# Jobs beside attention whole and alternating over two banks, rotary halves by transfers, five exponential buffers

**Profile.** How to read it: one execution, slowest core, us unless ns; L and a number is a source line. 1 busy time by engine, 2 the same in 40 slices (tenths; PEclk the granted TensorE clock), 3 DMA queues, 4 the chain that set the end, 5 groups by cost and what they waited for, 6 DMA issues and landing times.

```text
span 2271.4 us, 40520 instructions; the slowest of 8 cores (2263.2 to 2271.4 us)
## 1 busy us (share of the span) xinstructions
PE 1847.5 (81%) x10784; PEld 681.1 (30%) x10784; DVE 1412.1 (62%) x2208; ACT 1376.8 (61%) x1507; POOL 755.4 (33%) x632
## 2 busy tenths in 40 slices
PE   5998788899899887688878888787767766559998
PEld 2443333333233222222222222222222222224443
DVE  6677766666676667767666766655655664423444
ACT  2443577777667665667666876777867767650010
POOL 2654233355455444334333433333323310000000
PEclk9999899999999998889898998998988988879999
DMA  4444245665456465656455545545899898963564
GB/s 140 108 112 120 64 123 119 148 157 110 129 138 131 116 157 153 173 148 154 130 160 149 161 133 152 163 138 136 194 211 201 220 232 229 221 172 88 189 237 158
DMA packets 262606, 350.61 MB, mean 154 GB/s; under 512 B 109938, under 2 KB 175474, under 8 KB 260210
## 3 DMA queue, kind: packets, MB, share of 16 engines
q1 hardware_dynamic: 260802, 345.10, 58.3%
q10 hardware_dynamic: 1584, 2.92, 0.5%
HBM read 211.36 MB, written 136.45 MB: 153 GB/s over the span
## 4 chain that ended last, share of the span: by engine, by line
PE 43%; DVE 25%; DMA 12%; issue 10%; ACT 6%; SPq 2%; DVEq 1%; POOL 1%; ACTq 0%; POOLq 0%
PE JJ L812 10%; PE OO L796 7%; PE SC L1252 7%; PE JJ L428 6%; DMA rc<-arena 5%; ACT arena L870 4%; PE SC L772 4%; DMA rr_scr<-rc 4%; PE SC L644 4%; DVE arena L356 3%; DVE arena L372 3%; DVE arena L940 2%; DVE arena L939 2%; PE JJ L1268 1%; DVE arena L935 1%
## 5 line engine op out<-in xcount | busy, mean ns | idle before, releaser
L870 ACT ACTIVATE arena<-SC,nbias 128x1024 bf16<-128x1024 f32 x1024 | 1084.9, 1123 | 351.6 <-PE SC L774 226.8
L796 PE MATMUL OO<-arena 64*128 64x512 bf16 x4096 | 644.9, 398 | 74.3 <-DVE arena L880 71.7
L772 PE MATMUL SC<-arena 64*128 64x512 bf16 x1024 | 403.6, 396 | 117.7 <-ACT arena L870 109.0
L774 PE MATMUL SC<-arena 64*128 64x512 bf16 x1024 | 408.1, 400 | 0.0
L812 PE MATMUL JJ<-arena 128*128 128x512 bf16 x1536 | 401.8, 396 | 0.0
L428 PE MATMUL JJ<-arena 128*128 128x512 bf16 x768 | 218.3, 417 | 89.2 <-DVE nst L506 54.2
L796 PEld LDWEIGHTS OO<-arena 64*128 64x128 bf16 x4096 | 191.9, 97 | 286.5 <-issue 201.8
L449 POOL TENSOR_TENSOR arena<-arena 128x512 bf16<-128x512 bf16 x96 | 106.1, 1105 | 466.1 <-ACT arena L440 460.6
L772 PEld LDWEIGHTS SC<-arena 64*128 64x128 bf16 x1024 | 97.9, 96 | 443.0 <-issue 401.5
L1008 POOL TENSOR_TENSOR arena<-arena 64x512 bf16<-64x512 f32 x64 | 85.0, 1328 | 359.2 <-DMA arena<-rr_scr 347.2
L812 PEld LDWEIGHTS JJ<-arena 128*128 128x128 bf16 x1536 | 130.5, 100 | 243.2 <-issue 135.8
(11 more groups left out here) (112 smaller groups left out, 1975.8 us busy)
## 6 DMA issues: line engine op xcount, KB each, us to landing
ug_scr<-arena SPq DMA_DIRECT2D x192, 256.0 KB, 4.6
arena<-ug_scr SPq DMA_DIRECT2D x96, 512.0 KB, 7.0
t_scr<-arena SPq DMA_DIRECT2D x96, 512.0 KB, 7.6
arena<-wug SPq DMA_DIRECT2D x48, 512.0 KB, 5.2
arena<-t_scr SPq DMA_DIRECT2D x48, 512.0 KB, 8.7
arena<-t_scr SPq DMA_DIRECT2D x16, 1536.0 KB, 7.8
arena<-tab SPq DMA_DIRECT2D x56, 256.0 KB, 4.2
v_scr<-arena SPq DMA_DIRECT2D x64, 192.0 KB, 2.1
```

The lines of the kernel that those rows point to most:

```text
L772: PE.matmul(sc[:, 0:512], kk[0:64, hd, s * 128:(s + 1) * 128], qd[0:64, :], start=True, stop=True, tile_position=(0, 0))
L774: PE.matmul(sc[:, 512:1024], kk[64:128, hd, s * 128:(s + 1) * 128], qd[64:128, :], start=True, stop=True, tile_position=(64, 0)).then_inc( ...
L796: mm = PE.matmul(acc, vt[r:r + 64, ch, 64 * hd:64 * hd + 128], pt[r:r + 64, u * 512:(u + 1) * 512], start=(s == 0 and u == 0), stop=(s == ...
L870: AC.activation(P[n % 3], SC[n % 2], AF.Exp, bias=nbias[:, h % 4:h % 4 + 1], scale=0.125).then_inc(a_exp, 1)
```

**Old kernel.**

| what | before |
|---|---|
| measured time, median | 2297.29 us |
| span of the profiled execution (slowest of 8 cores) | 2271.4 us |
| busy: PE, ACT, DVE, POOL | 1847.5, 1376.8, 1412.1, 755.4 us |
| exponential L870, x1024 | 1123 ns each |
| evacuation of a product L851, x192 | 600 ns each |
| product matmul L812, x1536 | 396 ns each, as shown |
| mean granted TensorE clock, the 8 cores | 0.927 to 0.934 |
| DMA | 345.10 MB on the main queue, 58.3% |

**Reference program.**

```python
# x: (4, 4096, 1024) bf16; 16 heads of 64; FFN 1024 -> 3072 -> 1024
xn = layernorm(x)
q, k, v = xn @ Wq.T + bq, xn @ Wk.T + bk, xn @ Wv.T + bv   # split in heads
q, k = q*cos + rotate_half(q)*sin, k*cos + rotate_half(k)*sin
s = softmax(q @ k.T / 8) @ v @ Wo.T + bo
# FFN with fake quantisation (act_qdq: 16-bit grid from the tensor's maximum,
# lpbq_dequant: 4-bit weights in blocks of 32)
xa = act_qdq(xn)
up, gate = act_qdq(xa @ lpbq_dequant(w_up).T), act_qdq(xa @ lpbq_dequant(w_gate).T)
gate = act_qdq(gate * u16_grid(sigmoid(gate)))
g = silu(act_qdq(gate * up) @ lpbq_dequant(w_down).T)
y = x + s * g
```

**Patch.** Every job is now whole (8 matmuls in one iteration), and products, projections and norms stand in one list, sorted by step, that takes J0 and J1 in turn: job k waits until what reads job k-2 is done. The norm comes 9 steps after its projection. In an iteration the order is scores, values, job. The rotation matmul and the VectorE product out of its bank are gone: four transfers of 32 partitions each copy the projected tile KB with its halves of a head swapped into KX, GpSimd multiplies it by a sine table that now has the sign, and adds as before. In attention VectorE instead of ScalarE adds the bias and makes KB. There are five P buffers, and the values of a block's first steps start two steps later than before and catch up, two a step. The evacuation of a product comes 3 steps after it. In the front stage the bias of V is added by a 128-row matmul instead of a 1-row one.

```diff
-    return 17 + 3 * j if j < 96 else 305 + 4 * (j - 96)
-
-
-def ug_half(j):
-    return ug_step(j) + (0 if j < 96 else 2)
+    return 17 + 3 * j if j < 96 else 305 + (j - 96) * 385 // 96
 
 
 STEP_UG = dict((ug_step(j), j) for j in range(NUG))
-STEP_UGH = dict((ug_half(j), j) for j in range(NUG))
+
+
+NORM_LAG = 9
+JOBS = sorted([(ug_step(j), 1, j) for j in range(NUG)] + [(task_step(q), 2, q) for q in range(NFT, NTASK)]
+              + [(task_step(q) + NORM_LAG, 0, q) for q in range(NFT, NTASK)])
+JOB_NO = dict((job[1:], k) for k, job in enumerate(JOBS))
+JOBS_AT = {}
+for k_, job_ in enumerate(JOBS):
+    JOBS_AT.setdefault(job_[0], []).append(k_)
+
+
+V_LAG = 2
+EV_LAG = 3
+NPB = 5
+
+
+def v_step(n):
+
+    b, j = divmod(n, 16)
+    return max(n + 1, 16 * b + 1 + V_LAG + j // 2) if b else n + 1
+
+
+VALUES_AT = {}
+for n_ in range(NSTEP):
+    VALUES_AT.setdefault(v_step(n_), []).append(n_)
...
-    P = [carve(oP + k * 2048, BF16, 1024) for k in range(3)]
+    P = [carve(oP + k * 2048, BF16, 1024) for k in range(3)] + [carve(oEX + 2048 + k * 2048, BF16, 1024) for k in range(2)]
...
-    def kq_banks(q):
+    def job_bank(k):
+        return J0 if k % 2 == 0 else J1
+
+    def kq_bank(q):
         if q < NFT:
-            return (J0 if q % 2 == 0 else J1), OLO, OHI
-        return J1, J1, J1
+            return J0 if q % 2 == 0 else J1
+        return job_bank(JOB_NO[2, q])
+
+    def norm_bank(q):
+        return OHI if q < NFT else job_bank(JOB_NO[0, q])
+
+    def wait_kb(eng, q):
+        if q < NFT:
+            eng.wait_ge(a_kb, q + 1)
+        else:
+            eng.wait_ge(d_kb, q - NFT + 1)
+
+    def pe_wait_bank(k):
+
+        if k < 2:
+            PE.wait_ge(a_kb, NFT)
+            return
+        kind, i = JOBS[k - 2][1:]
+        if kind == 0:
+            PE.wait_ge(d_nr, i + 1)
+        elif kind == 1:
+            PE.wait_ge(a_ev, i + 1)
+        else:
+            PE.wait_ge(d_kb, i - NFT + 1)
...
     def act_kb(q):
         p, T, isq, g = TASKS[q]
         AC.wait_ge(pe_kq, q + 1)
-        if q >= 2:
-            AC.wait_ge(p_sq, q - 1)
-            AC.wait_ge(p_t1, q - 1)
-            AC.wait_ge(pe_rot, q - 1)
-        AC.activation(KB[q % 2], kq_banks(q)[0], AF.Identity,
+        wait_kb_free(AC, q)
+        AC.activation(KB[q % 2], kq_bank(q), AF.Identity,
                       bias=bkq[:, isq * PAIRS + p:isq * PAIRS + p + 1]).then_inc(a_kb, 1)
+
+    def dv_kb(q):
+        p, T, isq, g = TASKS[q]
+        DV.wait_ge(pe_kq, q + 1)
+        wait_kb_free(DV, q)
+        DV.tensor_scalar(KB[q % 2], kq_bank(q), bkq[:, isq * PAIRS + p:isq * PAIRS + p + 1], None,
+                         ALU.add).then_inc(d_kb, 1)
...
+    def sp_kx(q):
+
+        wait_kb(SY, q)
+        if q >= 2:
+            SY.wait_ge(p_t2, q - 1)
+        for r in range(4):
+            SY.dma_start(KX[q % 2][32 * r:32 * r + 32, :], KB[q % 2][32 * (r ^ 1):32 * (r ^ 1) + 32, :]).then_inc(
+                ld_kx[q % 2], 16)
+
+    def pl_t2(q):
+        g = TASKS[q][3]
+        PL.wait_ge(ld_kx[q % 2], NKX * 16 * (q // 2 + 1))
+        PL.wait_ge(ld_tab[g % 2], 16 * (g // 2 + 1))
+        if q >= 1:
+            PL.wait_ge(p_add, q)
+        PL.tensor_tensor(T2B, KX[q % 2], TAB[g % 2][:, 1, :], ALU.mult).then_inc(p_t2, 1)
...
-    def pe_rotate(q):
-        PE.wait_ge(a_kb, q + 1)
-        if q < NFT and q >= 1:
-            PE.wait_ge(d_t2, q)
-        PE.matmul(kq_banks(q)[1], R_sb, KB[q % 2], start=True, stop=True).then_inc(pe_rot, 1)
-
     def pe_norm(q):
         PE.wait_ge(p_sq, q + 1)
-        if q >= 1:
+        if q < NFT and q >= 1:
             PE.wait_ge(d_nr, q)
-        if q >= NFT:
-            PE.wait_ge(d_t2, q + 1)
-        bank = kq_banks(q)[2]
+        bank = norm_bank(q)
         for i in range(4):
             mm = PE.matmul(bank[:, 2 * i:2 * i + 2], SQB[:, i * 128:(i + 1) * 128], one2_sb, start=True, stop=True)
         mm.then_inc(pe_nrm, 1)
-
-    def dv_rope(q):
-        g = TASKS[q][3]
-        DV.wait_ge(pe_rot, q + 1)
-        DV.wait_ge(ld_tab[g % 2], 16 * (g // 2 + 1))
-        if q >= 1:
-            DV.wait_ge(p_add, q)
-        DV.tensor_tensor(T2B, kq_banks(q)[1], TAB[g % 2][:, 1, :], ALU.mult).then_inc(d_t2, 1)
 
     def dv_nred(q):
         p, T, isq, g = TASKS[q]
         DV.wait_ge(pe_nrm, q + 1)
         new = bst[:, 12:14]
...
-            PE.matmul(VP[j % 2], ONE[0:1, :], BVB[0:1, hf * 512:(hf + 1) * 512], start=False, stop=True).then_inc(pe_v, 1)
+            PE.matmul(VP[j % 2], IDT[:, 0:1].broadcast_to((128, 128)), BVB[:, hf * 512:(hf + 1) * 512],
+                      start=False, stop=True).then_inc(pe_v, 1)
...
-            vt, pt = VT[p % 2], P[n % 3]
+            vt, pt = VT[p % 2], P[n % NPB]
...
         for n in range(-1, NSTEP + 1):
             if n + 1 < NSTEP:
                 scores(n + 1)
-            if n in STEP_UGH and STEP_UGH[n] >= 96:
-                product(STEP_UGH[n], 1)
-            if n - 2 in STEP_TASK:
-                pe_proj(STEP_TASK[n - 2], 1)
-            if n - 5 in STEP_TASK:
-                pe_rotate(STEP_TASK[n - 5])
-            if n - 8 in STEP_TASK:
-                pe_norm(STEP_TASK[n - 8])
-
-            if n >= 18 and (n - 2) % 16 == 0:
-                values(n - 2)
-            if n >= 1 and (n < 16 or (n - 1) % 16 != 0):
-                values(n - 1)
-            if n in STEP_UG:
-                product(STEP_UG[n], 0)
-                if STEP_UG[n] < 96:
-                    product(STEP_UG[n], 1)
-            if n in STEP_TASK:
-                pe_proj(STEP_TASK[n], 0)
+            for m in VALUES_AT.get(n, ()):
+                values(m)
+            for k in JOBS_AT.get(n, ()):
+                pe_wait_bank(k)
+                kind, i = JOBS[k][1:]
+                if kind == 0:
+                    pe_norm(i)
+                elif kind == 1:
+                    product(i)
+                else:
+                    pe_proj(i)
...
-            AC.activation(EV[k], J0, AF.Copy).then_inc(a_ev, 1)
+            AC.activation(EV[k], job_bank(JOB_NO[1, j]), AF.Copy).then_inc(a_ev, 1)
...
-            if n - 2 in STEP_UGH:
-                evac(STEP_UGH[n - 2])
-            if n - 4 in STEP_TASK:
-                act_kb(STEP_TASK[n - 4])
+            if n - EV_LAG in STEP_UG:
+                evac(STEP_UG[n - EV_LAG])
...
-            if n >= 3:
-                AC.wait_ge(pe_pv, n - 2)
-            AC.activation(P[n % 3], SC[n % 2], AF.Exp, bias=nbias[:, h % 4:h % 4 + 1],
+            if n >= NPB:
+                AC.wait_ge(pe_pv, n - NPB + 1)
+            AC.activation(P[n % NPB], SC[n % 2], AF.Exp, bias=nbias[:, h % 4:h % 4 + 1],
                           scale=0.125).then_inc(a_exp, 1)
...
-            b, r = divmod(n - 17, 16)
+            b, r = divmod(n - 18, 16)
...
-            if n - 7 in STEP_TASK:
-                dv_rope(STEP_TASK[n - 7])
-            if n - 9 in STEP_TASK:
-                dv_nred(STEP_TASK[n - 9])
-            if n - 10 in STEP_TASK and (STEP_TASK[n - 10] - NFT) % 12 == 11:
-                dv_bias(2 + (STEP_TASK[n - 10] - NFT) // 12)
-            if n - 4 in STEP_UGH:
-                ug_max(STEP_UGH[n - 4])
-            if n == ug_half(95) + 5:
+            if n - 3 in STEP_TASK:
+                dv_kb(STEP_TASK[n - 3])
+            if n - NORM_LAG - 2 in STEP_TASK:
+                dv_nred(STEP_TASK[n - NORM_LAG - 2])
+            if n - NORM_LAG - 3 in STEP_TASK and (STEP_TASK[n - NORM_LAG - 3] - NFT) % 12 == 11:
+                dv_bias(2 + (STEP_TASK[n - NORM_LAG - 3] - NFT) // 12)
+            if n - EV_LAG - 2 in STEP_UG:
+                ug_max(STEP_UG[n - EV_LAG - 2])
...
             if n - 8 in STEP_TASK:
                 after(n, "add")
+                pl_t2(STEP_TASK[n - 8])
                 pl_add(STEP_TASK[n - 8])
...
+            if n - 5 in STEP_TASK:
+                sp_kx(STEP_TASK[n - 5])
+            if n - 12 in STEP_TASK and TASKS[STEP_TASK[n - 12]][2]:
+                sp_q_store(STEP_TASK[n - 12])
+            if n - EV_LAG - 2 in STEP_UG:
+                ev_store(STEP_UG[n - EV_LAG - 2])
```

More of the change, by code:

```diff
@@ L30 @@
 EPS_LN = 1e-5
+NKX = 4
 C_RNE = float(np.float32(1.5 * 2.0 ** 23))
@@ L152, in build_core @@
 def build_core():
-    nc = bass.Bass("TRN2", target_bir_lowering=False, num_devices=8)
+    nc = bass.Bass("TRN2", target_bir_lowering=False, num_devices=8, dynamic_dma_scratch_size=1024)
     PE, DV, AC, PL, SY = nc.tensor, nc.vector, nc.scalar, nc.gpsimd, nc.sync
@@ L178, in build_core @@
     rr_scr = dscr("rr_scr", [NBLK, 512], F32)
[L180 to L185, removed]
     one2 = np.zeros((128, 2), np.float32)
@@ L189, in build_core @@
     one2_c = nc.inline_tensor(one2.astype(BF), "c_one2").ap()
-    ones_c = nc.inline_tensor(np.ones((1, 128), BF), "c_ones").ap()
     id_c = nc.inline_tensor(np.eye(128, dtype=BF), "c_id").ap()
     sb = lambda nm, shp, dt: nc.alloc_sbuf_tensor(nm, shp, dt).ap()
-    ARENA = 211712
+    ARENA = 226304
+    oEX = 211712
```

(90 more changed lines are left out.)

4 lines of the change are left out of this document (removed).

**Effect.** Change in run time: +0.78%.

The changed kernel took 2314.72 us (median of 5), 1.0078 times the kernel before with an interval of 1.006 to 1.0096. On that chip the kernel before took 2280.6 us, 17 us less than on the first. The profiled execution of before spans 2271.4 us, 26 us under its median, and that of the changed kernel spans 2313.6 us, 1 us under its median. So of the difference between the two first traces only about 17 us is the change; the control on the other chip (2285.6 us, span 2281.6 us) stands nearer to the trace of before.

What follows compares the result with a forecast made beforehand. In attention TensorE and ScalarE were taken to hold each other up. Waits gone (140 us) plus rotation (30 us) less whole jobs (65 us) gave about 105 us gained, to 2195 us, range 2125 to 2265 us.

Steps and rivals of the forecast that it cites:

- the strongest way to the other side: Four transfers per task queue, holding GpSimd, KB, then VectorE in order, while whole jobs starve ScalarE: 2320 us; slower 0.10.
- counter-case: Whole kernel: transfers hold GpSimd, KB and VectorE in program order and whole jobs starve ScalarE, giving 2320 us.
- its sum: Whole kernel: 140 us of waits plus 30 us of rotation less 65 us for whole jobs, about 105 us gained.
- the front stage even: Front stage: GpSimd takes one more product per task but TensorE loses a rotation, so no net gain or loss.
- removed rotation: TensorE: 72 rotation matmuls go, saving about 30 us with their seams; in the front stage it offsets GpSimd's added product.
- every coupling to VectorE: Attention, TensorE's waits: two or three steps of slack, about 4 us, each; two thirds of 211 us gone, 140 us.
- 132 more whole jobs: Attention after step 305: halves become whole jobs, each adding some 0.5 us idle before an exponential, about 65 us lost.
- bias pass: Attention: the bias pass leaves ScalarE, 72 times about 0.7 us, much of it overlapping with ScalarE's own limit.
- The last stretch: End of attention: DMA is busy 0.99 of the time, so it can't shrink by much.
- the clock: TensorE's clock, 0.91 and 0.80 before, may come back in part with fewer long idles; no time given.

Runs made afterwards that it cites:

- the control: The changed kernel run again, unedited, on another chip than its first timing: 1.0029 times the kernel before (1.0003 to 1.0055), 2285.6 us.

**Why the prediction was wrong.**

Forecast was a gain of about 105 us, to 2195 us; measured was a loss of 0.8%, to 2314.72 us, near the 2320 us that the prediction gave as the strongest way to the other side.

**The main cause is the four small transfers for each of 96 tasks.** The prediction had their cost in its counter-case alone, put it at nothing in its sum, and called the front stage even. With the transfers left out and all else as changed, the mean span of the cores fell to 2208.3 us, where the changed kernel has 2272.9 us on one chip and 2300.4 us on another, and the kernel before 2267.7 us. So the transfers cost about 65 us, and the rest of the change gains 59 us. (The 92 us against the other chip are too much: the kernel before was 17 us slower there as well.) By time, the one execution of that kernel took 2215.06 us beside a median of 2281.7 us for the kernel before on its chip; with the norm moved too, four executions bear it out, 2218.9 us beside 2280.6 us. Of the 65 us, 26 us lie in the front stage (to the first exponential), 9 us in the attention steps 0 to 690, which hold all products, and 28 us in the steps after them. The front stage was far from even in itself: without transfers it ended at 243.3 us, 18 us before that of the old kernel, and with them at 269.2 us.

**Most of that is GpSimd's wait for them in its program order.** With the transfers issued but not waited for by GpSimd, the kernel took 0.9865 times the kernel before, where the unedited change took 1.0029 on the same chip; that is 44 of the 65 us of mean span. The median issue takes 0.575 us of SyncE, four stand in a row, and a median of 2.4 us passes from an issue to the landing. In the front stage GpSimd therefore starts the rotary product 4.3 to 4.8 us after the projected tile KB, instead of 2.4 us. It reaches its next square late, and TensorE waits 24.2 us there at the norm matmul for squares (2.0 us without transfers). TensorE's clock went down with the waits: its mean granted share over the first 265 us is about 0.95 on most cores with the change (0.84 on two of them in the second trace), and 0.97 before the change, without transfers and with transfers that GpSimd doesn't wait for. The prediction balanced GpSimd's added product against TensorE's removed rotation by busy time; the added wait in order was the term it missed. The other 21 us are what the transfers cost when GpSimd doesn't wait for them; how that divides into SyncE's queue, the wait before KB is written again and contention was not separated.

One transfer of 128 partitions in place of four of 32, with the same bytes, took 0.9902 times the kernel before. The Trainium skill, "DMA: Bandwidth & Descriptors", section "Anatomy of one DMA — SWDGE (gpsimd) path", gives each transfer of its path a fixed cost of about 2.0 us whatever its size. These transfers go through SyncE, but the trace is near that rule: 1.8 us was the shortest landing and 2.4 us the median for 32 KB, and 3.0 us the median of the one transfer of 128 KB, though single ones took up to 12.2 us.

**Slack behind the norm was assumed and not there, and not enough where it was.** The prediction gave every coupling to VectorE two or three steps of slack and took 140 us of waits as gone. In the change products, projections and norms stand in one list that takes two banks in turn. The list hands a norm's bank to the job two places on. With the norm 9 steps after its projection and the next projection at step 10, that job came 1 or 2 steps after the norm for 48 of 72. Jobs waited 125.3 us for the norm's maximum, where projections had waited 78.2 us. With the norm after 7 steps the kernel took 0.9953 times the kernel before, and steps 0 to 690 took 13.2 us less than in the control, though on another chip; without transfers the same move gave 11.3 us in those steps. Yet with 3 steps or more of slack behind every norm jobs still waited 91.8 us, and the projections' share of it, 79.4 us, is as long as before the change. So the step that two or three steps of slack take two thirds of these waits away failed there too; why VectorE comes so late was not tested. The values' wait for the block's evacuation also stayed (73.1 us after 65.9 us). Only the wait for the rotary product, 91.1 us, really went, and TensorE waited 48 us longer for exponentials instead (147.6 after 99.6 us).

**Whole jobs: the mechanism was seen, its price was wrong.** The prediction charged 65 us for 132 more whole jobs that leave ScalarE without scores. (All 96 later products and all 72 projections beside attention become whole, 168 jobs, so at its own price the term was 84 us.) ScalarE's wait for scores did rise, from 226.1 to 502.6 us. But with halves put back, the steps up to 690 took 23 to 43 us longer, not shorter (1278.2 and 1291.6 us, against 1248.3 and 1255.4 us). So a rise of 276 us in ScalarE's idle time is no measure of lost time. In these steps, on the mean of the cores, TensorE itself was busy for 1036 and 1037 us with halves, against 1018 and 1017 us with whole jobs for the same matmuls, and waited 253 and 237 us for other engines, against 235 and 229 us. The Trainium skill, "TensorEngine Tiling (Array Packing)", section "Key Properties", says that a change of tiling mode drains TensorE. Each half more stands between row-tiled matmuls and adds such changes. The runs agree in sign, but none measured one change by itself, and in one of the two TensorE's clock was lower as well (0.93 from 300 to 1500 us, against 0.94), so this reading is argued and not shown.

**What was right.** The removed rotation showed: PE's busy time fell by 48.9 us, and ACT's by 54.3 us with the bias pass gone (72 times about 0.7 us was said). Without the transfers the kernel is 59 to 67 us faster than the one before; taken from the 2297.29 us measured first that is an estimate of 2230 to 2238 us, within the forecast's range.

**The last stretch and the clock.** The prediction said that the last stretch, where DMA is nearly always busy, can't shrink by much. It grew, from 498.9 us to 510.3 us (531.1 us on the first chip), for the steps 690 to 1023, and it could shrink: without transfers it took 482.0 us. Behind it stands a loop of small transfers behind large ones, as the chain of waits of the changed kernel shows:

```profile
1884.91 10.10 DMA rc<-arena
1895.36 8.88 DMA rr_scr<-rc
...
1907.16 12.26 DMA rc<-arena
1919.77 7.90 DMA rr_scr<-rc
```

The transfers in these rows carry 2 KB each, and a block of 16 steps takes 22 to 27 us around them. The four rotary transfers join the same queue until step 880 or so. TensorE's clock did not come back, as the prediction thought it might: the cores' means are 0.916 to 0.923, after 0.927 to 0.934. Without the transfers they are 0.933 to 0.939.

**What to carry to other kernels.**

When a matmul is replaced by transfers, do not compare busy times. Count the serial issues plus the landing, and ask which engine waits for the result in program order and what stands behind it; here waiting for four transfers per task cost 44 us and the transfers 65 us in all, and turned a gain of 59 us into a small loss. If several transfers are needed, fewer and larger ones help, since the reader waits for the last issue: one for four gave back 35 us here. In a list that hands banks round, slack is not the number of banks but the distance in steps to the job that takes the bank next: count it for every kind of job, the short ones above all, and ask how late its reader really comes: 3 steps still left 91.8 us of waits here. Small gains and losses need the control on the same chip.

**What the runs showed of the hardware.**

The same program against the same kernel before came out at 1.0078 on one chip and 1.0029 on another, with intervals that do not meet. Most of the difference between their traces, 21 of 27 us, lies in the last attention steps, from about 1525 us on (531.1 against 510.3 us); DMA is busy 0.82 to 0.93 of the time there from 1600 to 2000 us. A 2 KB transfer took 8 to 18 us in the chain of waits there. In the kernel before the medians of the two kinds are 11.5 and 8.0 us from 1850 to 2000 us, and 2.8 and 3.1 us over the whole kernel. One wait cost TensorE twice. At 1130 us it had waited 3.61 us for the norm's maximum; by then the granted clock was 0.50, the lower of its two levels, and the projection behind the wait took 3.57 us for its 8 matmuls. At 659 us, at full clock, the same kind took 1.89 us.
